# First expert layer: the order in which weights are loaded and split

**Trace summary.** One profiled execution on the slowest core, in us unless ns is written; L12 is line 12 of the kernel. 1 busy time (PEld: TensorE's weight loads), 2 busy tenths in 40 slices (PEclk: granted clock), 3 DMA queues, 4 the chain that ended last, 5 costly groups with the idle time before them and its releaser, 6 DMA issues. The chain is left out here.

```text
span 2581.2 us, 51630 instructions
## 1 busy us (share of the span) xinstructions
PE 1739.1 (67%) x16960; PEld 1328.4 (51%) x16961; DVE 1538.9 (60%) x3225; ACT 1209.2 (47%) x2930; POOL 1391.2 (54%) x1549
## 2 busy tenths in 40 slices
PE   3899981654557611788348888888306999999950
PEld 1566761333346511455225666666205888888840
DVE  3777762788956654566858888888402333333333
ACT  2667751466647631455335655565103444444420
POOL 5555562486735586343157877887272333333346
PEclk9999996767778755899679999999657999999985
DMA  4756533324356334300100000000226301111135
GB/s 117 210 159 165 165 85 109 113 71 147 130 190 203 125 97 150 153 0 0 41 7 1 1 1 1 1 1 1 88 104 248 119 33 41 41 41 36 38 124 152
DMA packets 145635, 226.24 MB, mean 88 GB/s; under 512 B 77760, under 2 KB 104640, under 8 KB 138176
## 3 DMA queue, kind: packets, MB, share of 16 engines
q1 hardware_dynamic: 120416, 165.87, 19.8%
q0 software_dynamic: 13824, 37.77, 4.6%
q10 hardware_dynamic: 11232, 20.45, 2.4%
HBM read 114.15 MB, written 109.90 MB: 87 GB/s over the span
## 5 line engine op out<-in xcount | busy, mean ns | idle before, releaser
L2821 POOL TENSOR_TENSOR ex_ul<-ex_u,ex_uh 128x256 f16<-128x256 f32 x273 | 182.8, 670 | 365.9 <-ACT ex_uh L2860 365.9
L2910 DVE SCALAR_TENSOR_TENSOR ex_u<-ex_silu,ex_scales,bank 128x256 f32<-128x256 f32 x273 | 131.1, 480 | 232.6 <-ACT ex_silu L2855 154.6
L989 POOL TENSOR_SCALAR ew_stage<-ew_stage,ew_lowest,ew_highest 128x128 f32<-128x128 f32 x216 | 188.5, 883 | 41.3 <-ACT ew_stage L981 31.3
L2860 ACT CAST ex_uh<-ex_u 128x256 f16<-128x256 f32 x273 | 110.5, 405 | 204.8 <-DVE ex_u L2910 193.4
L1016 PE MATMUL bank<-ident,ew_stage 128*128 128x128 f32 x336 | 73.6, 369 | 192.6 <-DVE ew_stage L1005 150.3
L219 PE MATMUL bank<-ex_weights,ex_uh 128*128 x546 | 149.0, 273 | 23.8 <-POOL ex_ul L2821 23.7
L1016 PEld LDWEIGHTS bank<-ident,ew_stage 128*128 128x128 f32 x336 | 53.3, 189 | 209.3 <-issue 155.5
L2855 ACT ACTIVATE ex_silu<-bank,ex_scales 128x256 f32<-128x256 f32 x273 | 129.0, 473 | 67.5 <-PE bank L221 65.3
L2974 PE MATMUL bank<-ex_xh,ex_weights 128*128 128x256 f16 x546 | 149.9, 274 | 7.9 <-SPq L2811 6.1
L2363 ACT ACTIVATE b_s<-bank,b_minus_max 128x128 f32<-128x128 f32 x256 | 92.0, 392 | 131.5 <-DVE b_minus_max L2468 131.5
L219 PE MATMUL bank<-ex_xh,ex_weights 128*128 128x256 f16 x546 | 149.6, 274 | 0.0
(11 more groups left out here) (450 smaller groups left out, 6265.8 us busy)
## 6 DMA issues: line engine op xcount, KB each, us to landing
qr<-a_qr SPq DMA_DIRECT2D x32, 1024.0 KB, 4.5
ew_stage<-in_L_ffn_w SPq DMA_DIRECT2D x24, 896.0 KB, 6.8
wx<-ew_turned SPq DMA_DIRECT2D x8, 2240.0 KB, 10.3
ex_weights<-wx SPq DMA_DIRECT2D x8, 2240.0 KB, 9.2
a_srel<-qr SPq DMA_DIRECT2D x64, 256.0 KB, 4.7
f_xn<-routed_rows SPq DMA_DIRECT2D x39, 256.0 KB, 2.9
expert_rows_out<-f_silu_and_u SPq DMA_DIRECT2D x39, 256.0 KB, 2.1
expert_rows_in<-a_zero_rows SPq DMA_DIRECT2D x6, 1664.0 KB, 14.9
```

What stands on the lines that cost most here:

```text
L989: self.core.nc.gpsimd.tensor_scalar(x, x, self.col(self.lo, j)[:, g:g + 1], self.col(self.hi, j)[:, g:g + 1], ALU.max, ALU.min).then_inc(s ...
L2821: nc.gpsimd.tensor_tensor(ul[:, j % SL, :], uu[:, j % SL, :], uh[:, j % SL, :], ALU.subtract)\
L2910: nc.vector.scalar_tensor_tensor(uu[:, j % SL, :], sil[:, j % SL, :], sc[:, j // FB, FB + j % FB:FB + j % FB + 1], bk.tile(("p", j))[:, MT ...
```

**Old kernel.**

| what | value |
|---|---|
| measured, median of 3 | 2587.56 us (2576.81 to 2587.61) |
| the profiled execution | 2582.96 us, span 2581.2 us |
| TensorE busy | 1739.1 us, 67% of the span |
| VectorE busy | 1538.9 us, 60% |
| GpSimd busy | 1391.2 us, 54% |
| ScalarE busy | 1209.2 us, 47% |
| first expert layer in the trace | from 409.9 us to about 1025 us |

**Reference program.**

```python
def _expert(xf, w1, w3, w2):
    return jax.nn.silu(xf @ w1) * (xf @ w3) @ w2
...
logits = xf @ router_w + router_b
topk_vals, topk_idx = jax.lax.top_k(logits, BEST_K)
...
routed = jax.vmap(_expert, in_axes=(None, 0, 0, 0))(xf, routed_w1, routed_w3, routed_w2)
routed_out = jnp.einsum('etd,te->td', routed, gates)
shared_out = jax.vmap(_expert, in_axes=(None, 0, 0, 0))(xf, shared_w1, shared_w3, shared_w2).sum(axis=0)
return (routed_out + shared_out).reshape(B, S, D)
```

**Change tried.** The sync queue loads the router, the shared experts and the tables of places first, then the routed experts with a semaphore of their own, and the ring's parts 0 to 2 last. The router and the shared experts are split before chunk 0, as before; ScalarE splits the routed experts in chunk 0 after the splits of its activations, VectorE in chunk 0 after the statistics. The load of part 3 waits for the routed experts' low parts; TensorE waits for them before the routed tiles.

```diff
 @block.sync
-                for j in range(3):
-                    ew.load(sp, j, bk, a)
                 sp.dma_start(str_[:, :, :], a["L0_ffn_router_w"].rearrange("(k p) n -> p k n", p=P)).then_inc(router, 16)
                 sp.dma_start(rb[:, :], a["L0_ffn_router_b"].partition_broadcast(P)).then_inc(router, 16)
                 for i, n in enumerate(("w1", "w3")):
-                    sp.dma_start(st13[:, i, 0:R, :, :], a["L0_ffn_routed_" + n].rearrange("e (k p) n -> p e k n", p=P))\
-                        .then_inc(loaded, 16)
                     sp.dma_start(st13[:, i, R:E, :, :], a["L0_ffn_shared_" + n].rearrange("e (k p) n -> p e k n", p=P))\
                         .then_inc(loaded, 16)
-                sp.dma_start(st2[:, 0:R, :], a["L0_ffn_routed_w2"].rearrange("e p n -> p e n")).then_inc(loaded, 16)
                 sp.dma_start(st2[:, R:E, :], a["L0_ffn_shared_w2"].rearrange("e p n -> p e n")).then_inc(loaded, 16)
                 pl.load(sp, a)
-                sp.wait_ge(w_done, 2)
+                for i, n in enumerate(("w1", "w3")):
+                    sp.dma_start(st13[:, i, 0:R, :, :], a["L0_ffn_routed_" + n].rearrange("e (k p) n -> p e k n", p=P))\
+                        .then_inc(routed_loaded, 16)
+                sp.dma_start(st2[:, 0:R, :], a["L0_ffn_routed_w2"].rearrange("e p n -> p e n")).then_inc(routed_loaded, 16)
+                for j in range(3):
+                    ew.load(sp, j, bk, a)
+                sp.wait_ge(routed_w_done, 2)
...
 @block.scalar
-                act.wait_ge(loaded, 6 * 16)
-                nc.scalar.activation(flat(w13h[:, :, :, :, :]), flat(st13), ACT.Copy, scale=WS).then_inc(wh_done, 1)
-                nc.scalar.activation(flat3(w2h[:, :, :]), flat3(st2), ACT.Copy, scale=WS).then_inc(wh_done, 1)
+                act.wait_ge(loaded, 3 * 16)
+                nc.scalar.activation(flat(w13h[:, :, shared, :, :]), flat(st13[:, :, shared, :, :]), ACT.Copy, scale=WS)\
+                    .then_inc(wh_done, 1)
+                nc.scalar.activation(flat3(w2h[:, shared, :]), flat3(st2[:, shared, :]), ACT.Copy, scale=WS).then_inc(wh_done, 1)
...
                         for s in range(S):
                             split(k, s)
+                        if k == 0:
+                            act.wait_ge(routed_loaded, 3 * 16)
+                            nc.scalar.activation(flat(w13h[:, :, routed, :, :]), flat(st13[:, :, routed, :, :]), ACT.Copy, scale=WS)\
+                                .then_inc(routed_wh_done, 1)
+                            nc.scalar.activation(flat3(w2h[:, routed, :]), flat3(st2[:, routed, :]), ACT.Copy, scale=WS)\
+                                .then_inc(routed_wh_done, 1)
...
 @block.vector
-                        v.scalar_tensor_tensor(flat(w13l[:, :, :, :, :]), flat(st13), WS, flat(w13h[:, :, :, :, :]),
+                        v.scalar_tensor_tensor(flat(w13l[:, :, shared, :, :]), flat(st13[:, :, shared, :, :]), WS,
+                                               flat(w13h[:, :, shared, :, :]), ALU.mult, ALU.subtract).then_inc(w_done, 1)
+                        v.scalar_tensor_tensor(flat3(w2l[:, shared, :]), flat3(st2[:, shared, :]), WS, flat3(w2h[:, shared, :]),
                                                ALU.mult, ALU.subtract).then_inc(w_done, 1)
-                        v.scalar_tensor_tensor(flat3(w2l[:, :, :]), flat3(st2), WS, flat3(w2h[:, :, :]), ALU.mult, ALU.subtract)\
-                            .then_inc(w_done, 1)
...
                     if 0 <= k + 4 < CHUNKS:
                         stats(k + 4)
                     if k >= 0:
+                        if k == 0:
+                            dve.wait_ge(routed_wh_done, 2)
+                            v.scalar_tensor_tensor(flat(w13l[:, :, routed, :, :]), flat(st13[:, :, routed, :, :]), WS,
+                                                   flat(w13h[:, :, routed, :, :]), ALU.mult, ALU.subtract).then_inc(routed_w_done, 1)
+                            v.scalar_tensor_tensor(flat3(w2l[:, routed, :]), flat3(st2[:, routed, :]), WS, flat3(w2h[:, routed, :]),
+                                                   ALU.mult, ALU.subtract).then_inc(routed_w_done, 1)
                         for n in range(ew.SUBS):
                             ew.vector(dve, 2 * k + 1, n, bk)
...
 @block.tensor
                 pl.totals(pe, bk, ("tot",))
+                pe.wait_ge(routed_w_done, 2)
                 pe.wait_ge(pl.s_table, pl.TILES_AT)
```

**After the run.** New time over old: 0.9916, so faster.

The changed kernel takes 2561.36 us (median of 4, 2557.19 to 2563.76) and the kernel before, beside it, 2584.11 us (2576.81 to 2587.61): a ratio of 0.9916 with a 95% interval of 0.9893 to 0.9939, so 16 to 28 us faster. The profiled execution took 2562.34 us, its span is 2560.6 us.

The account below looks back on a forecast made before the run. It took a serial 42.6 us path to the first rows as the bound, and VectorE as busiest in the chunk stages. 25 us less 6.6 gave 18 to 20, taken as 20: 2567 us, range 2556 to 2578.

Parts of the forecast that it names:

- The path is serial: From the phase's start to chunk 0's first normalized rows: loads, ScalarE's and VectorE's splits, then rows, one serial path of 42.6 us.
- The shorter loads land in 11 to 12 us instead of 25: At the phase's start: eight issues in a row and the last landing, estimated at 11 to 12 us instead of 25.
- near 427 on the old trace: Chunk 0's first normalized rows were to come near 427 instead of 452.5, 25 us earlier.
- A fifth of the splitting remains: Before chunk 0, two of ten experts: splitting falls from 6.79 to 1.4 us on ScalarE, 8.30 to 1.7 on VectorE.
- The rest returns in chunk 0: Four fifths of the splitting move into chunk 0: VectorE's 6.6 us given back in full, ScalarE's 5.4 us cost nothing.
- The next layer's parts, last in the queue, might stall VectorE in chunks 0 and 1: Strongest opposing case: the next layer's late weights stall VectorE in chunks 0 and 1 by over 20 us.
- The price set on this, 2592 us: Kernel time forecast, at about 2592 us, if the next layer's weights stall VectorE in chunks 0 and 1.
- the 20 us named with it: The VectorE stall in chunks 0 and 1, put at over 20 us, in the case ending at about 2592 us.
- The sum was 18 to 20 us, taken as 20: Whole kernel: 25 us gained before the first rows less 6.6 us returned in chunk 0, 18 to 20, taken as 20.

**Why the time fell as predicted, and which terms were mis-sized.**

The main cause of the gain is that chunk 0 no longer waits for weights that it does not use. In the kernel before, ScalarE's first split of weights started 24.95 us after the phase's start, when 2.7 MB of the next layer (the ring's parts 0 to 2) and all ten experts had landed; in the changed kernel it starts after 5.80 us, with the router and two shared experts. These 19.15 us are the largest part of the 30.67 us by which the first normalized rows come earlier; 11.52 us are splitting taken off the path, of which about 6.5 come back in chunk 0.

Both loads that left the path matter. With only the order changed (next layer last, everything still split first) the first split started after 14.24 us and the kernel took 2570.23 us against 2580.13. With the whole change except that order it started after 13.38 us and the kernel took 2564.4. With the whole change except that the shared split still waited for the routed weights it started after 18.65 us and the kernel took 2570.12. In sequence, 10.71 of the 19.15 us come from the order and 8.44 from no longer waiting for the routed weights, with the shared ones loaded ahead of them; taken away from the finished change, the order costs 7.6 us and the shorter wait 12.85. The two overlap, as both put bytes ahead of the same split in the same queue, so neither figure is the share of a part by itself.

The Trainium skill, DMA: Bandwidth & Descriptors, section Queues, rings and completion order, says that every DMA engine takes a queue's descriptors in ring order. By that a small load waits behind the large ones issued before it, and the traces agree: the 8 KB of router weights landed 8.0 us after their issue behind the next layer's parts and 1.8 us after it in front. The lines of the DMA view, before and after (KB, us from issue to landing):

```profile
f_stage_router<-in_L_ffn_router_w SPq DMA_DIRECT2D x1, 8.0 KB, 8.0
f_stage_router<-in_L_ffn_router_w SPq DMA_DIRECT2D x1, 8.0 KB, 1.8
```

Step by step, the prediction said:

- The path is serial: the loads' landing, ScalarE's split, VectorE's split, statistics, first rows. It held; the terms of the two traces add up to the 30.67 us without a rest. But it is a path by the order of the instructions and not by data: the rows are made from `h` and the statistics and read no weight. In the changed kernel chunk 0's own statistics were complete 3.7 us after the phase's start (its `f_rstd` at 420.42), 8.2 us before its first rows at 428.62; between them stand the wait for the loads, the splits on ScalarE and VectorE, and the 2.6 us of statistics, which are chunk 1's. The first matmul that reads a weight starts at 434.75. What it would bring to put the first rows ahead of the splits was not tried.
- The shorter loads land in 11 to 12 us instead of 25. This is the term that was mis-sized: 5.80 us. Besides 2.9 us for a landing it held some 8 to 9 us for eight issues in a row. With nothing ahead of them the eight took 3.93 us in all (416.71 to 420.64), and the split waits for no more than the first five, which were out after 2.48 us; it started 3.3 us later. The first rows came at 11.9 us after the phase's start, where about 17 had been forecast (near 427 on the old trace).
- A fifth of the splitting remains: 1.4 us on ScalarE and 1.7 on VectorE. Measured 1.61 and 1.89, the second with the router's low part in it.
- The rest returns in chunk 0, VectorE's 6.6 us in full and ScalarE's 5.4 for nothing. Chunk 0 grew by 6.52 us, all of it VectorE's. ScalarE had finished its routed splits at 451.17 (449.27 and 1.90), while VectorE reached them only at 455.75, without a wait. From the first rows to the end of the phase, three kernels with the splits of the routed experts in chunk 0 took 590.5 to 592.5 us and two with them ahead of it 583.6 to 584.4: 6 to 9 us come back. With the routed experts' low parts written twice in chunk 0, it grew by another 6.73 us and that stretch took 596.8 us.
- The next layer's parts, last in the queue, might stall VectorE in chunks 0 and 1. They did not: in the changed kernel its 48 reductions over those parts show no idle time ahead of them, the first at 446.49. The load of the fourth part was held back in the sync queue by 27.4 us (18.9 before), and no other engine shows a wait for a load of these parts. The price set on this, 2592 us, stands for a stall of some 25 us; the 20 us named with it would only have cancelled the gain.
- The sum was 18 to 20 us, taken as 20. The phase itself got 24.6 us shorter, 5.2 to 6.2 us of it more than thought, by the mis-sized landing (11 to 12 less 5.80). The medians differ by 22.75 us, with an interval of 16 to 28 that holds both 20 and 24.6, so the time of the whole kernel does not show the miss. The forecast time, 2567 us, is 5.6 us above the measured 2561.36; 3.45 us of that are the kernel before, which ran at 2584.11 beside the changed one and not at 2587.56.

**What to carry to other kernels.**

At a phase's start, follow the first chunk back to the exact bytes it needs, issue those first under a semaphore of their own, and put what is wanted later behind them. See too whether an engine stands at a wait only because the instructions behind it, which need none of the bytes, come later in its order. Work moved off such a path into a steady stage is paid for at the rate of that stage's busiest engine, here 6.5 us of VectorE for the 6.4 that left the path, and nothing for ScalarE's; it is the wait that disappears for good. A load's price should be read from an issue with the same queue ahead of it: eight of them cost 3.9 us in an empty queue where those in a full one had taken up to 6.6 us each.

**What had not been expected of the hardware.**

In these traces the length of a load's issue depends on what was issued ahead of it. In the kernel before, one shared load of 256 KB held the sync queue for 6.61 us, and in the changed kernel two of them took 0.98 us together. Timeline of the kernel before:

```profile
413.60 0.79 SPq L1423 DMA_DIRECT2D ew_stage<-in_L_ffn_routed_w  x1
414.43 6.61 SPq L1425 DMA_DIRECT2D ew_stage<-in_L_ffn_shared_w  x1
```

Timeline of the changed kernel:

```profile
417.66 0.98 SPq L1426 DMA_DIRECT2D ew_stage<-in_L_ffn_shared_w  x2
```

With the next layer's parts put ahead in the changed kernel the same two took 2.03 us. It is not the bytes ahead alone: in the kernel before, the 1 MB load issued just before the 6.61 us, behind the same parts, took 0.79. What makes the difference was not tried.

The same first-layer bytes landed 4.4 us later with the shared experts grouped in front (18.65 us after the phase's start, in the kernel whose first split waits for them all) than with routed and shared loads in turn (14.24 us, in the kernel before with only the next layer's parts moved behind). In the first case the small tables lay between them and the routed loads, the three routed issues held the queue for 8.0 us, and the next layer's parts were issued at 12.3 us, before the routed ones had landed; in the second they were issued at 11.0 us, before the last had landed too. Which of these costs the 4.4 us was not tried. In the changed kernel it costs nothing, since ScalarE asks for the routed weights only at 29.05 us.
